# Cross attention and a top-2 mixture of experts on one core: routing inside the attention steps, rows scattered into a region per expert, tiles of 128 rows, outputs summed in DRAM

## The chip, the core and the metric

The kernel runs on one core of a Trainium2 chip. Its engines work side by side and meet only at semaphores: TensorE (PE) multiplies matrices, VectorE (DVE) and ScalarE (ACT) work on elements, GpSimd (POOL) works on elements and issues indirect DMAs, and SyncE (SP) issues most other DMAs. The metric is the device time of one execution in microseconds, lower is better. The kernel before took 1225.42 us, the median of three runs (1220.54 to 1228.93).

## The reference

There are B = 32 batches of S = 112 rows of D = 256 numbers. Each batch attends to a context of T = 375 rows with 16 heads of 16 columns; then each row passes through two of eight experts. Cut to what matters:

```python
x = x + attention(layernorm(x), ctx, ctx, mask)       # 16 heads, a mask of 112 x 375
h = layernorm(x)                                      # 3584 rows of 256
logits = h @ router_w.T + router_b                    # 8 experts
topk_vals, topk_idx = top_k(logits, 2)
topk_w = softmax(topk_vals)
for e in range(8):
    cw = sum(where(topk_idx == e, topk_w, 0))
    y = gelu(h @ w1[e].T + b1[e]) @ w2[e].T + b2[e]   # 256 -> 1024 -> 256
    out = out + y * cw
x = x + layernorm(out + h) * ln_w + ln_b
```

So 7168 (row, expert) pairs go through the experts. Products are formed from pairs of half-precision numbers (a high part and the remainder), three matmuls for one product.

## The kernel before, in words

The program is four blocks, one after another; at the end of each all engines meet and the semaphores are cleared.

**Attention block** (functions `attention_block`, `split_steps`). 35 steps, numbered -1 to 34 with the middle ones in a loop that runs on the chip; in step i the batch i + 1 is projected, the row maxima of batch i are found (`find_max`, L744 on PE, L577 on DVE), batch i - 1 attends (L756, L759, L771 on PE, the exponentials at L416 on ACT), batch i - 2 gets its output projection (L825), and batch i - 3 is normalised and its router logits are formed. Every engine has its own order of operations, written out by hand in 13 slots of a step. The three banks `sa` for the maxima are freed by DVE (L577), so PE waits there for DVE when that is late. The normalised rows go to a DRAM tensor `rows`. Beside this the weights of the experts are loaded, split in a high and a low part, the first layer's kept, the second's stored to DRAM (`w2_halves`).

**Routing block** (`route_block`). It starts when all logits are there. About 90 operations of DVE, each waiting for the one before, find the two best experts of every row, the place of every pair in a list sorted by expert (each expert padded to whole tiles of 256), and by one-hot matrices and matmuls the inverse lists `take` and `put`: which row each place takes, and where its result goes. The second layer's weights are loaded meanwhile (L936).

**Expert block** (`expert_block`, `expert_steps`). NT = 35 tiles of TS = 256 rows. POOL gathers the rows of tile i + 3 by indirect DMAs (L1168), PE transposes them (L1209, at the start of the step before the one that uses them), DVE splits them (L1298, L1302), PE multiplies by the first layer (L1241 to L1243, 48 matmuls of 256 columns into two banks `hb`), ACT applies the gelu (L1279), DVE splits the result (L1309, L1311), and one step later PE multiplies by the second layer (L1255 to L1257, 48 matmuls of 256 columns into `yb`). DVE adds the bias (L1323), and POOL scatters the 256 results to the tensor `y` (L1177), every pair to a place of its own. POOL also adds `ln_b` to the attention's result X, one batch in a step (L1189).

**Combine block** (`combine_block`). SP loads two results and the normalised row of every row (`y_read`, `row_loads`, 24 DMAs of 448 KB); ACT weights the second result, PE and POOL add, DVE adds the weighted first (L1475) and takes the statistics (L1489), POOL finds the root, ACT normalises, POOL multiplies by `ln_w`, and POOL or DVE adds X (L1508). SP stores the output in 8 DMAs.

Of the kernel before, what the change touches and what calls it, by code (L numbers as in the profile page):

```python
# [54 lines left out]
TS = 256  # L55
NT = (2 * B * S + E * (TS - 1)) // TS
NB = NT * TS // P
WIDTHS = (S, E, P, B, NB, NT * E)


def split_steps(eng, step):

    def edge(i):
        step(i, i % 2, i + 1 < B, 0 <= i < B, 1 <= i <= B, 2 <= i <= B + 1, i >= 3, i + 2 < B, i + 3 < B)
    for i in (-1, 0, 1, 2, 3, 4):
        edge(i)
    pairs = (B - 3 - 5) // 2
    with eng.Fori(0, pairs) as j:
        for u in range(2):
            step(j * 2 + (5 + u), 1 - u, True, True, True, True, True, True, True)  # L70
    for i in range(5 + 2 * pairs, B + 3):
        edge(i)
# [8 lines left out]
def attention_block(nc, sems, ctx, t, keep_all, rows, w2_halves):  # L81
# [5 lines left out]
    w2_halves = w2_halves.rearrange("k p b n -> b p k n")  # L87
    X, L = keep_all["X"], keep_all["logits"]
    w1h, w1l = (keep_all[n][:].rearrange("p e f d -> p (e f d)").rearrange("p (b n) -> p b n", b=B)
                for n in ("w1h", "w1l"))  # L90
    row_tiles = rows[1:1 + B * S, :].rearrange("(b s) n -> b s n", b=B)
# [59 lines left out]
    rstd2 = sb("rstd2", [S, 1], F32)  # L151
    shift2 = sb("shift2", [S, 1], F32)
    xn2 = sb("xn2", [S, 2, D], F32)
# [6 lines left out]
    w2_out = sb("w2_out", [P, 2, PIECE], F16)  # L160
# [19 lines left out]
    ones, keep_diag = borrow(S, P), borrow(S, S)  # L180
    stats1 = borrow(S, B, 6)

    sa = [ps(f"sa{k}", [P, 512], F32) for k in range(NA)]
# [14 lines left out]
    loaded = {n: sem("ld_" + n) for n in ("x0", "x", "w", "small", "mask_k", "wo", "fixed")}  # L198
    prep = sem("prep")
# [29 lines left out]
    n_stored = [sem(f"n_stored{u}") for u in range(2)]  # L229
# [23 lines left out]
    def _(sp):  # L253
# [14 lines left out]
        sp.dma_start(keep_all["fixed"][:], t["fixed"]).then_inc(loaded["fixed"], 16)  # L268

        def step(i, u, project, find, attend, output, norm, split_next, load_next):  # L270
# [6 lines left out]
            if attend:  # L277
# [4 lines left out]
                sp.dma_start(w2_halves[i - 1], w2_out[:]).then_inc(w_stored, 16)  # L282
# [32 lines left out]
            if norm:  # L315

                w = 1 - u
                sp.wait_ge(loaded["x"], 16)
                sp.wait_ge(n_made, i - 2)
                sp.dma_start(row_tiles[i - 3], xn2[:, w, :]).then_inc(n_stored[w], 16)  # L320

        sp.wait_ge(filled, 3)
        split_steps(sp, step)
        for u in range(2):
            sp.wait_ge(n_stored[u], 8 * B)
# [757 lines left out]
def expert_steps(eng, step):  # L1083
# [4 lines left out]
    for i in (-1, 0, 1, 2):  # L1088
        edge(i)
# [559 lines left out]
```

## Time and profile before

| | |
|---|---|
| median of three runs | 1225.42 us |
| profiled execution, its own time | 1225.27 us |
| its span, first to last instruction | 1223.3 us |
| PE busy | 1057.0 us (86%) |
| DVE busy | 847.8 us (69%) |
| ACT busy | 577.3 us (47%) |
| POOL busy | 426.8 us (35%) |
| data moved by DMA | 149.38 MB |

The profiled execution lies 0.15 us from the median, and 2.0 us of it are outside the span. The page of a profile gives shares of the whole span; this program has stages with different limits, so the busy time of each engine in each stage (a window of the span) is what is read first, then the waits in a stage, then the order of time around one place. A row of the order of time has its start, its duration, the engine, the line of the kernel, the operation and its operands, and in brackets the idle time before it with what ended that.

### The profile page before, as it was taken

To read this page: it belongs to the slowest core of one execution; us is meant where nothing else is said; L and a number is where in the kernel's file an instruction comes from. 1 tells how busy PE (TensorE), PEld (TensorE's weight loads), DVE (VectorE), ACT (ScalarE), POOL (GpSimd) and SP (SyncE) were. 2 spreads that over 40 slices of the span, in tenths; PEclk is the share of its full clock that TensorE was granted. 3 is DMA by queue.
4 is the path that set the end of the run, shared out by engine and by line. 5 is a ranking of instruction groups with operands and counts; after the bars stand their busy time and mean duration, and the time that the engine had idled before them with its cause. 6 is when DMAs were issued, how large, how long until landed. Compare 5 with 4: busy or idle time off the path is not lost. (4 is left out here: it accounts for less than half of the span.)

```text
span 1223.3 us, 32276 instructions
## 1 busy us (share of the span) xinstructions
PE 1057.0 (86%) x10438; PEld 772.1 (63%) x10439; DVE 847.8 (69%) x2500; ACT 577.3 (47%) x1243; POOL 426.8 (35%) x427
## 2 busy tenths in 40 slices
PE   1499999999999999999999414999999999999372
PEld 1255566666656666666666213888888888888251
DVE  5676778777777777777777594566666666666268
ACT  2456666666666666666666201333333333333143
POOL 3232323232323323232331043244444444442155
PEclk9699999999999999999999656999999999999777
DMA  9645556556565556555553342111111111120595
GB/s 226 149 141 148 152 160 171 146 171 163 152 168 148 164 147 169 155 171 156 165 139 104 118 168 79 41 52 45 45 47 51 48 46 43 51 51 28 122 226 156
DMA packets 131794, 149.38 MB, mean 122 GB/s; under 512 B 37333, under 2 KB 117538, under 8 KB 130594
## 3 DMA queue, kind: packets, MB, share of 16 engines
q1 hardware_dynamic: 124002, 130.06, 38.8%
q0 software_dynamic: 6720, 18.36, 4.8%
q10 hardware_dynamic: 1024, 0.35, 0.2%
q8 instruction: 27, 0.44, 0.2%
q14 instruction: 21, 0.17, 0.0%
HBM read 94.03 MB, written 54.35 MB: 121 GB/s over the span
## 5 line engine op out<-in xcount | busy, mean ns | idle before, releaser
L577 DVE CUSTOM_DVE_ANT_0 sa<-sa,mask_add 112x375 f32<-112x375 f32 x512 | 270.3, 569 | 42.5 <-PE sa L744 41.5
L416 ACT ACTIVATE pt<-sb 125x448 f32<-125x448 f32 x384 | 208.4, 543 | 123.5 <-PE sb L759 119.5
L1279 ACT ACTIVATE g<-hb,b 128x256 f32<-128x256 f32 x280 | 117.4, 470 | 269.2 <-PE hb L1243 269.2
L744 PE MATMUL sa<-stack 96*112 96x375 f16 x512 | 166.8, 346 | 27.6 <-DMA stack<-spill 21.2
L1241 PE MATMUL hb<-xt,w1h 128*128 128x256 f16 x560 | 153.6, 274 | 1.7 <-DVE xt L1302 1.7
L1242 PE MATMUL hb<-xt,w1h 128*128 128x256 f16 x560 | 153.7, 274 | 0.0
L1243 PE MATMUL hb<-xt,w1l 128*128 128x256 f16 x560 | 153.6, 274 | 0.0
L1255 PE MATMUL yb<-w2h,hh 128*128 x560 | 152.6, 273 | 0.0
L1256 PE MATMUL yb<-w2l,hh 128*128 x560 | 152.6, 273 | 0.0
L1257 PE MATMUL yb<-w2h,hl 128*128 x560 | 152.6, 273 | 0.0
L1309 DVE CAST hh<-g 128x512 f16<-128x512 f32 x140 | 67.2, 480 | 122.9 <-ACT g L1279 122.9
L756 PE MATMUL sb<-mb,sel 126*128 126x448 bf16 x384 | 136.8, 356 | 9.9 <-DMA mb<-neg_top 7.6
L1177 POOL DMA_INDIRECT y<-ys,put_now x70 | 74.4, 1063 | 197.3 <-DVE ys L1323 178.9
L771 PE MATMUL ot<-pt,vt 125*17 125x112 f32 x3072 | 142.5, 265 | 0.4 <-ACT pt L416 0.3
L350 POOL TENSOR_TENSOR ctl<-ct,cth 128x750 f16<-128x750 f32 x32 | 51.7, 1615 | 256.1 <-ACT cth L401 256.1
L759 PE MATMUL sb<-stack 96*128 96x224 f16 x768 | 137.6, 260 | 0.0
L744 PEld LDWEIGHTS sa<-stack 96*112 96x112 f16 x512 | 64.7, 129 | 71.1 <-issue 25.6
L1311 DVE TENSOR_TENSOR hl<-g,hh 128x512 f16<-128x512 f32 x140 | 102.6, 733 | 4.8
L759 PEld LDWEIGHTS sb<-stack 96*128 96x128 f16 x768 | 76.1, 99 | 46.9 <-issue 0.6
L771 PEld LDWEIGHTS ot<-pt,vt 125*17 125x17 f32 x3072 | 52.7, 95 | 70.3 <-issue 64.8
L1168 POOL DMA_INDIRECT xr<-rows,take_now x70 | 69.5, 993 | 46.7 <-issue 20.6
L365 POOL TENSOR_TENSOR qm<-qf,keep 128x448 f32<-128x448 f32 x32 | 36.2, 1130 | 113.8 <-ACT qf L439 113.8
(224 smaller groups left out, 2221.7 us busy)
## 6 DMA issues: line engine op xcount, KB each, us to landing
stack<-spill SPq DMA_DIRECT2D x192, 149.8 KB, 3.1
w_in<-in_w SPq DMA_DIRECT2D x32, 512.0 KB, 4.7
ct<-in_ctxT SPq DMA_DIRECT2D x32, 375.0 KB, 3.2
spill<-kh SPq DMA_DIRECT2D x64, 187.5 KB, 3.4
w_halves<-w_out SPq DMA_DIRECT2D x32, 256.0 KB, 3.3
spill<-qh SPq DMA_DIRECT2D x64, 112.0 KB, 2.4
y<-y SPq DMA_DIRECT2D x16, 448.0 KB, 12.9
spill<-kl SPq DMA_DIRECT2D x32, 187.5 KB, 3.4
```

Source lines behind the costliest of these rows:

```text
L416: nc.scalar.activation(pt[0:KC, n % 4, :], sbk[n % NS][0:KC, 0:HG * S], ACT.Exp, scale=SCORE_SCALE).then_inc(b_exp[n], 1)
L577: V.tensor_tensor_reduce(sa[h % NA][0:S, 0:T], sa[h % NA][0:S, 0:T], mask_add[:], 1.0, -3.0e38, ALU.add, ALU.max, top[:, u, h:h + 1]).then ...
L744: MM(sa[h % NA][0:S, 0:T], stack[:, u, h // 2, T + q:T + q + S], stack[:, u, h // 2, 0:T], start=True, stop=True).then_inc(a_scored[h], 1)
L756: MM(sbk[n % NS][:, 0:HG * S].rearrange("p (h s) -> p h s", h=HG), sel[:], mb[:, w, g * HG:(g + 1) * HG, c, :], start=True, stop=False)
L759: last = MM(sbk[n % NS][:, 2 * S * q:2 * S * (q + 1)], stack[:, w, 2 * g + q, KC * c:KC * c + P], stack[:, w, 2 * g + q, T:ROW], start=Fal ...
L771: last = MM(ot[32 * j:32 * j + DV, g * S:(g + 1) * S], vt[:, w, c, HG * g + j, :], pt[0:KC, n % 4, j * S:(j + 1) * S], start=(c == 0), sto ...
L1241: MM(out, w1h[:, e1, a, cols], xt[:, u, a, :], start=(a == 0), stop=False)
L1242: MM(out, w1h[:, e1, a, cols], xt[:, u, HALVES + a, :], start=False, stop=False)
L1243: last = MM(out, w1l[:, e1, a, cols], xt[:, u, a, :], start=False, stop=(a == HALVES - 1))
L1255: MM(out, hh[:, w, f, tok], w2h[:, e2, f, :], start=(f == 0), stop=False)
L1256: MM(out, hh[:, w, f, tok], w2l[:, e2, f, :], start=False, stop=False)
L1257: last = MM(out, hl[:, w, f, tok], w2h[:, e2, f, :], start=False, stop=(f == FC - 1))
```

## The change

It does six things.

1. **Routing moves into the attention steps.** Two batches at a time are routed, in the steps 6, 7, 8, ... 34: in the even ones DVE compares the logits (`compare_logits`), POOL orders the experts (`order_experts`, 11 small operations), DVE picks (`pick_experts`), PE counts ranks (`rank_rows`, 8 small matmuls) onto a running total `run`, DVE reads them (`read_ranks`); in the odd ones DVE places (`place_rows`), ACT normalises the two batches into `stage`, and POOL scatters `stage` by four indirect DMAs of 112 rows (`spread_rows`). A scattered row has 265 numbers: the row, the number of its home, and its weights for the eight experts. It goes to `xs`, where each expert has a region of 4096 rows. Batches 30 and 31 are routed at the start of the expert block, and batches 28 and 29 in the last step.
2. **The routing block is gone.** At the start of the expert block DVE makes a table of the expert and the first row of every tile, and SP fills the rest of each expert's last tile with rows of zeros (7 + 8 DMAs).
3. **Tiles have 128 rows**, NT = 63. SP loads a tile by one direct DMA from `xs` (L1202), into two buffers `xr`. POOL copies the home numbers and weights of a tile out of `xr` (`meta`, L1262); `load` waits for this copy and for the transpose before it fills the buffer again. There are four `hb` banks, each used for its own quarter.
4. **The second layer's matmuls**: the high and the low part of a weight lie side by side, so one matmul of 512 columns takes the place of two of 256, into two halves of a bank, which DVE adds in two operations.
5. **Outputs are summed in DRAM.** ACT multiplies a tile's result by its weights (L1400); POOL adds it by one indirect accumulating DMA (L1256) to `acc`, which the attention steps have set to the normalised rows. Each of these waits for the one before.
6. **The combine block is gone.** The expert block ends with 8 loads of `acc` (rows of one partition side by side) and the layer norm of 32 batches, in which no sums are formed.

The core of the diff:

```diff
-TS = 256
+TS = 128
...
+def rank_rows(nc, pe, r, c, q):
+
+    MM, both, ranks = nc.tensor.matmul, r["both"], r["ranks"]
+    pe.wait_ge(c["chain"], PICK // 2 * q + 7)
+    reached(pe, c["counted"], q)
+    for n, last in ((0, "before"), (1, "before"), (2, "all")):
+        MM(ranks[:, n, :], r["one"][:], r["run"][:], start=True, stop=False)
+        if n > 0:
+            MM(ranks[:, n, :], r["all"][:], both[:, 0, :], start=False, stop=False)
+        done = MM(ranks[:, n, :], r[last][:], both[:, min(n, 1), :], start=False, stop=True)
+    done.then_inc(c["ranked"], 2)
...
+                if n == 0 and pick:
+                    compare_logits(nc, dve, rt, rc, i - 6)
+                if n == 9 and pick:
+                    pick_experts(nc, dve, rt, rc, i - 6)
+                if n == 11 and pick:
+                    read_ranks(nc, dve, rt, rc, i - 6)
+                if n == (2 if not isinstance(i, int) or i < B + 2 else 11) and spread:
+                    place_rows(nc, dve, rt, rc, first_of(i))
...
+            if pick:
+                if isinstance(i, int) and i == 6:
+                    pool.wait_ge(router_set, 2)
+                pool.wait_ge(most_out, i - 4)
+                order_experts(nc, pool, rt, rc, i - 6)
+            if spread:
+                spread_rows(nc, pool, rt, rc, xs, first_of(i), first_of(i), filled, 6)
...
+        def load(i, u):
+
+            at = sp.value_load(tile_row[0:1, i:i + 1] if isinstance(i, int) else tile_row[0:1, bass.ds(i, 1)],
+                               min_val=0, max_val=E * ROOM + (E - 2) * TS)
+            if not isinstance(i, int) or i >= 2:
+                sp.wait_ge(turned, i - 1)
+                sp.wait_ge(meta_set, i - 1)
+            sp.dma_start(xr[:, u, :], xs[bass.ds(at, P), :]).then_inc(rows_in[u], 16)
...
+        def step(i, u, first, second, turn, more, bias):
+            w = 1 - u
+            if bias:
+
+                G.tensor_tensor(X[:, i - 3, :], X[:, i - 3, :], ln_b, ALU.add).then_inc(biased, 1)
+            if second:
+                made, stored = counted(i), counted(16 * (i - 1))
+                pool.wait_ge(norm_in, 32)
+                pool.wait_ge(y_scaled, made)
+                reached(pool, y_stored, stored)
+                G.tensor_copy(put_now[:], meta[:, w, 0:1].bitcast(U32)).then_inc(put_set, 1)
+                put = counted(i)
+                pool.wait_ge(norm_in, 32)
+                pool.wait_ge(put_set, put)
+                G.indirect_dma_start(acc, bass.IndirectOffsetOnAxis(ap=put_now[:], axis=0), ys[:, w, :], None,
+                                     compute_op=ALU.add).then_inc(y_stored, 16)
+            if turn:
+                landed = counted(by_parity(i + 1, w))
+                pool.wait_ge(norm_in, 32)
+                pool.wait_ge(rows_in[w], landed)
+                G.tensor_copy(meta[:, w, :], xr[:, w, D:XROW]).then_inc(meta_set, 1)
...
+                    both = yb[w][:].rearrange("p (k d) -> p k d", k=K)
+                    if f == 0:
+                        MM(both, hh[:, w, f, :], w2[:, e2, f, :, :], start=True, stop=False)
+                    last = MM(yb[w][:, 0:D], hl[:, w, f, :], w2[:, e2, f, 0, :], start=False, stop=False)
+                    if f > 0:
+                        last = MM(both, hh[:, w, f, :], w2[:, e2, f, :, :], start=False, stop=(f == FC - 1))
...
+            if second:
+                act.wait_ge(meta_set, i)
+                act.wait_ge(y_out, i)
+                nc.scalar.mul(ys[:, w, :], ys[:, w, :], meta[:, w, bass.ds(e2 + 1, 1)]).then_inc(y_scaled, 1)
```

How the order of the instructions moves, at two places.

POOL, one step of the expert block's loop, before (`xr` are the gathered rows, `ys` the results of a tile):

```order
L1168 DMA xr<-rows,take_now 128x256 x2
L1189 ISA
L1189 TENSOR_TENSOR X<-X,ln_b 112x256
L1157 REGISTER_ALU
L1177 DMA y<-ys,put_now 16129x256 x2
```

and now (`r_stage` holds `ln_b` there):

```order
L1246 TENSOR_TENSOR X<-X,r_stage 112x256
L1240 ISA
L1252 COPY put_now<-meta 128x1
L1256 DMA acc<-ys,put_now 3712x256
L1240 ISA
L1262 COPY meta<-xr 128x9
```

The gather of a later tile, which stood ahead of the scatter on POOL, is gone; a copy out of the newly loaded tile stands behind the scatter of the tile two before it.

PE, the end of an even step of the attention, before (`ot` collects the heads' outputs, L858 transposes a normalised batch):

```order
L771 MATMUL ot<-pt,vt 17x112 x4
L858 MATMUL sa<-ident,xn 128x112 x2
L771 MATMUL ot<-pt,vt 17x112 x8
L756 MATMUL sb<-mb,sel 128x448
```

and now:

```order
L1053 MATMUL sa<-ident,xn 128x112 x2
L966 MATMUL ot<-pt,vt 17x112 x4
L232 ISA
L235 MATMUL sa<-r_run,r_one 112x8
L238 MATMUL sa<-r_both,r_before 112x8
L235 MATMUL sa<-r_run,r_one 112x8
L237 MATMUL sa<-r_both,r_all 112x8
L238 MATMUL sa<-r_both,r_before 112x8
L235 MATMUL sa<-r_run,r_one 112x8
L237 MATMUL sa<-r_both,r_all 112x8
L238 MATMUL sa<-r_both,r_all 112x8
L966 MATMUL ot<-pt,vt 17x112 x4
```

Eight small matmuls, three of them of single precision (`r_one`), stand between the last two groups of the attention's value products.

## Rows read from the trace of the kernel before

**Rows 1.** Busy time by stage: PE, PEld, DVE, ACT, POOL, clock, DMA share, GB/s

```profile
45.00:675.00 630.00, 608.63 (x6596) 386.18 (x6595) 480.28 (x1665) 409.57 (x875) 190.15 (x186) 0.99 0.55 153
...
750.00:1139.00 389.00, 387.00 (x3496) 344.16 (x3496) 243.74 (x484) 117.39 (x280) 164.65 (x166) 0.99 0.15 45
...
1148.00:1223.00 75.00, 33.28 (x112) 23.34 (x112) 48.27 (x159) 27.72 (x60) 36.98 (x47) 0.73 0.87 198
```

**Rows 2.** In order of time: where the blocks end and begin

```profile
692.46 0.17 DVE L669 SCALAR_TENSOR_TENSOR logits<-sa,rb 112x8 f32<-112x8 f32 x1 [0.83 <-PE sa L696]
...
694.22 1.96 SPq L936 DMA_DIRECT2D w2h<-w_halves  x4
...
750.58 0.39 PE L1241 MATMUL hb<-xt,w1h 128*128 128x256 f16 x1 [1.71 <-DVE xt L1302]
...
1138.55 0.27 PE L1257 MATMUL yb<-w2h,hl 128*128 x1
```

**Rows 3.** PE's waits in the attention: us in total, times, longest

```profile
PE sa L744 <- DVE top L577: 5.3, 8, 0.9
```

**Rows 4.** In order of time: PE in one attention step

```profile
302.20 0.21 PE L694 MATMUL pj<-xth,wh 128*128 128x112 f16 x1
302.25 0.21 PE L695 MATMUL pj<-xtl,wh 128*128 128x112 f16 x1
...
312.67 0.35 PE L756 MATMUL sb<-mb,sel 126*128 126x448 bf16 x1
312.87 0.36 PE L759 MATMUL sb<-stack 96*128 96x224 f16 x2
...
315.46 1.12 PE L825 MATMUL pj<-wo,att 128*112 128x256 f32 x4
```

**Rows 5.** In order of time: a DVE operation on 128 elements

```profile
703.46 0.28 DVE L1008 TENSOR_TENSOR count<-count 112x128 f32<-112x128 f32 x1
```

**Rows 6.** In order of time: a POOL operation on 256 elements

```profile
310.30 0.73 POOL L383 TENSOR_TENSOR X<-X,bo_all 112x256 f32 x1
```

**Rows 7.** In order of time: the turn from one expert tile to the next

```profile
880.79 0.60 PE L1209 MATMUL tb<-ident3f,xr 128*128 128x128 f32 x4
...
881.30 0.43 DVE L1309 CAST hh<-g 128x512 f16<-128x512 f32 x1 [1.20 <-ACT g L1279]
881.77 0.69 DVE L1311 TENSOR_TENSOR hl<-g,hh 128x512 f16<-128x512 f32 x1
...
883.02 0.76 DVE L1323 SCALAR_TENSOR_TENSOR ys<-yb,b 128x256 f32<-128x256 f32 x2
...
880.43 0.84 ACT L1279 ACTIVATE g<-hb,b 128x256 f32<-128x256 f32 x2 [1.78 <-PE hb L1243]
...
884.57 1.00 POOL L1177 DMA_INDIRECT y<-ys,put_now  x1 [5.48 <-DVE ys L1323]
885.88 1.14 POOL L1177 DMA_INDIRECT y<-ys,put_now  x1 [0.30 <-issue]
```

**Rows 8.** ACT and PE weight loads: out<-in, count, busy us, mean ns, idle before

```profile
L465 ACT ACTIVATE vt<-pj 125x256 f32<-125x256 f32 x31 | 11.8, 380 | 0.4 <-PE pj L696 0.4
L1241 PEld LDWEIGHTS hb<-xt,w1h 128*128 x540 | 52.8, 98 | 5.8
```

**Rows 9.** In order of time: four short ACT operations

```profile
303.00 1.45 ACT L439 ACTIVATE qf<-pj,bq_par,parity 128x112 f32<-128x112 f32 x4 [0.92 <-PE pj L696]
```

**Rows 10.** DMAs by line: KB each and us from issue to landing

```profile
w2l<-w_halves SPq DMA_DIRECT2D x4, 1024.0 KB, 15.7
...
out<-y SPq DMA_DIRECT2D x8, 448.0 KB, 3.5
...
y<-ys,put_now POOLq DMA_INDIRECT x70, 2.6
...
ident_c<-in_ident SPq DMA_DIRECT2D x1, 49.0 KB, 1.7
```

**Rows 11.** A group of the combine block: count, busy us, mean ns, idle before

```profile
L1475 DVE SCALAR_TENSOR_TENSOR y<-y,cw,zb 112x256 f32<-112x256 f32 x28 | 13.0, 471 | 29.5 <-PE zb L1429 25.2 <-DMA y<-y 4.2
```

More of the change, by code:

```diff
@@ L78, in reached, with first_of, route_buffers @@
         eng.wait_ge(sem, count)
-def attention_block(nc, sems, ctx, t, keep_all, rows, w2_halves):
+def first_of(i):
+    return i - 6 if isinstance(i, int) and i % 2 == 0 else i - 7
+def route_buffers(sb, ps):
+    bank = ps("sa2", [P, 512], F32)
+    r = {"bank": bank, "ranks": bank[0:S, 448:448 + 3 * E].rearrange("p (n e) -> p n e", n=3)}
+    for name, shape, dt in (("rstd2", [S, B, 1], F32), ("shift2", [S, B, 1], F32), ("home", [S, B, 1], I32),
+                            ("before", [S, S], BF16), ("all", [S, S], BF16), ("one", [1, S], F32), ("run", [1, E], F32),
+                            ("lower", [S, E, E], F32), ("which", [S, K, 2 * E], F32), ("first", [1, E], F32),
+                            ("logits", [S, 2, E], F32), ("part", [S, 2, E // 2], F32),
+                            ("most", [S, 2, 1], F32), ("above", [S, 2, E, E], F32), ("level", [S, 2, E, E], F32),
+                            ("gap", [S, 2, E], F32), ("weight", [S, 2, E], F32), ("order", [S, 2, E], F32),
+                            ("pick", [S, K, 2, E], F32), ("both", [S, 2, E], BF16), ("kept", [S, 2, E], F32),
+                            ("sum", [S, 2, 1], F32), ("share", [S, 2, 1], F32), ("prod", [S, 2, K, E], F32),
+                            ("place", [S, 2, K], F32), ("slot", [S, 2, K], U32), ("stage", [S, 2, XROW], F32)):
+        r[name] = sb("r_" + name, shape, dt)
+    return r
@@ new lines, in weigh, with stage_rows @@
+def weigh(nc, act, r, c, q):
+    act.wait_ge(c["chain"], PICK // 2 * q + 1)
+    nc.scalar.activation(r["weight"][:], r["gap"][:], ACT.Exp).then_inc(c["weighed"], 2)
+def stage_rows(nc, act, r, c, X, q, b):
+    reached(act, c["spread"], 32 * q)
+    reached(act, c["rows_in"], 16 * q)
+    for n in range(2):
+        last = nc.scalar.activation(r["stage"][:, n, 0:D], X[:, b + n, :], ACT.Identity, scale=r["rstd2"][:, b + n, :],
+                                    bias=r["shift2"][:, b + n, :])
+    last.then_inc(c["staged"], 2)
@@ new lines, in _ @@
+        load(0, 0)
+        load(1, 1)
+        sp.wait_ge(c["rows_in"], 32)
+        sp.dma_start(ln_b, t["ln_b"].to_broadcast([S, D])).then_inc(norm_in, 16)
+        sp.dma_start(ln_w, t["ln_w"].to_broadcast([S, D])).then_inc(norm_in, 16)
+        def step(i, u, first, second, turn, more, bias):
+            if more:
+                load(i + 3, 1 - u)
+        expert_steps(sp, step)
+        sp.wait_ge(y_stored, 16 * NT)
+        sums = acc[0:B * S, :].rearrange("(s b) d -> s b d", b=B)
+        for n in range(B // LB):
+            sp.dma_start(rows[:, n * LB:(n + 1) * LB, :], sums[:, n * LB:(n + 1) * LB, :]).then_inc(sum_in[n], 16)
@@ new lines, in finish @@
+        def finish(n):
+            for b in group(n):
+                pool.wait_ge(scaled, b + 1)
+                G.tensor_tensor(rows[:, b, :], rows[:, b, :], X[:, b, :], ALU.add).then_inc(final_pool, 1)
+        pool.wait_ge(y_stored, 16 * NT)
+        G.memset(minus_half, -0.5).then_inc(half_set, 1)
+        pool.wait_ge(half_set, 1)
+        root(0)
+        for n in range(2, NG):
+            root(n - 1)
+            scale(n - 2)
+            if EDGES[n - 1] <= BY_POOL:
+                finish(n - 2)
@@ L1198, in _ @@
+        root(LAST)
+        scale(LAST - 1)
     @block.tensor
@@ L1510, in _, with finish @@
[L1510 to L1517 removed]
+        def finish(n):
+            for b in group(n):
+                dve.wait_ge(scaled, b + 1)
+                V.tensor_tensor(rows[:, b, :], rows[:, b, :], X[:, b, :], ALU.add).then_inc(final, 1)
+        dve.wait_ge(biased, B)
+        look(0)
+        look(1)
```

887 lines of the change are left out of this document (383 added, 504 removed).

## The prediction

> **What bounds the kernel now.** I read the busy time by stage first. In the attention PE is busy 608.6 of 630 us, at a clock of 0.99, in the expert stage 387.0 of 389, and in the combine stage 33.3 of 75, where the DMA share is 0.87 and DVE has 48.3 us of work [rows 1]. So two stages run at PE's pace, and the last one at that of DMAs and DVE. The order of time gives the seams: the last attention work ends at 692.6, the first expert matmul starts at 750.6, the last ends at 1138.8, and the span at 1223.3 [rows 2]. That is A = 692.6, R = 58.0 for routing, X = 388.2 for experts, C = 84.5 for the rest. Each part of the change touches one of the four.
>
> **A, the attention.** Removed: one DMA a step, off every path. Added for two batches on PE: five half-precision matmuls of 8 columns and three of single precision. Small half-precision matmuls follow each other by 0.05 us, and a group of four single-precision passes on 256 columns takes 1.12 us, 0.28 a pass [rows 4]. With two passes each I get from 5 x 0.05 + 6 x 0.05 = 0.55 to 0.25 + 6 x 0.28 = 1.9 us, and take 0.6, because 8 columns are nearer the short rows. PE has no room for them, so they count in full. DVE gets two comparisons of 128 elements, 0.28 each [rows 5], behind the first maxima of an even step. PE already waits for DVE there, eight times, up to 0.9 us [rows 3], so I let 0.5 of that 0.56 show on PE (bounds: 0, if it fits the slack; 1.9, with all ten added DVE operations at 0.17 to 0.28). Together 1.1 us for each of 14 pairs: **+15** (0 to +50). POOL's eleven small operations and four scatters take about 9 us of two steps; POOL is busy 190 of 630 us [rows 1], which covers them, and if not, PE waits in `rank_rows` (a rival).
>
> At the end nothing covers them. Step 33's four scatters at 1.3 us (884.57 to 885.88 [rows 7]) stand ahead of step 34's root, on which the last normalisation waits: +3. Batches 28 and 29 then need POOL's chain (a 256-element operation takes 0.73 [rows 6], small ones I put at 0.3), ranks, places, four scatters of 5.2 us and a landing of 2.6 [rows 10], while the last logits take some 4: **+13** (8 to 20). A becomes 720.6.
>
> **R, to the first expert matmul.** The 58 us of dependent DVE work go. What comes: 1.6 us to change blocks (692.6 to 694.2 [rows 2]); comparison, ordering, ranks and places about 6; then four scatters and landing, 0.8 + 5.2 + 2.6 = 8.6, beside the tile table of DVE (some 25 operations, 6 us) and SP's 8 fills with an address read each, 1 us apiece and a landing, which end later, about 19 after the block's start; then a tile's load 2.1, address 0.6, transposes and split 1.2. R = **25** (20 to 33). The second layer's weights, eight loads whose later four landed after 15.7 us [rows 10], are needed one step later and are hidden; they cost only if they slow the small DMAs, inside the bounds. First matmul at 745.6.
>
> **X, the experts.** First PE's own work for a tile of 128, D. Two transposes: half of 0.60 less the overlap, 0.25 [rows 7]. 48 matmuls of 128 columns: the 112-column row gives 0.049 [rows 4], at 2.4 GHz 16 columns more are 0.0067, so 0.0555 each, 2.66. Eight of 512 and eight of 256 columns: 448 columns take 0.20 [rows 4], so 0.215 + 0.109, 2.6. D = 5.5; 63 tiles would be 347 against 388. The Trainium skill, "TensorE: Matmul & The Clock Gate", section on the back-to-back issue gap, says that a stream of weight load and matmul pairs sustains about 81 ns a matmul at 128 columns. By that D would be 6.7, and the rows at 0.049 with the same 128 x 128 weights speak against it, though only in runs of twelve.
>
> But a buffer's round trip is longer than D. Tile i + 3 goes into the buffer of tile i + 1; its load waits for POOL's copy of tile i + 1's home numbers; that copy stands behind the scatter of tile i - 1 on POOL; the scatter waits for the result that PE finishes at the end of step i. And PE needs tile i + 3 at the start of step i + 2. Call L the time from the end of step i to that landing, step by step:
> - the last gelus and DVE's last split are still ahead of the result: the last first-layer matmul ends 0.33 before the step's end, + 0.13, + two gelus 0.78 (a 256-column pair 0.84 [rows 7], four 112-column ones 1.45 [rows 9]), + split 0.29 + 0.42 (half-size of 0.43 and 0.69 [rows 7]), + 0.25 for DVE's expert number: 1.65
> - two bias operations, each 0.42 (two overlapped ones 0.76 [rows 7]): 2.5
> - ACT's scaling 0.38 [rows 8] and its wait: 3.0
> - POOL's copy: 3.3; the scatter starts 0.79 after its release (883.78 to 884.57) and takes 1.0 [rows 7]: 5.1
> - POOL's second copy: 5.3; SP: 5.4
> - the load of 136 KB: between 1.7 and 2.6 [rows 10], I take 2.1: L = 7.5, with PE's own start 7.6.
>
> A stalled step starts at S, ends at S + D, and step + 2 can't start before S + D + L, so two tiles take D + L: T = (5.5 + 7.6) / 2 = **6.55 us a tile**. Both ends: 6.2 (load 1.7, each copy 0.1) and 7.3 (small operations at their full-size price, D at 5.9). About 60 tiles go at T, 393, and the first and last steps and the cold clock take 17: X = **410** (388 to 457), 22 more than before. PE would be idle 1 us in each tile, for its load. DVE, 5.3 us a tile, and ACT fit under 6.55.
>
> **C, the end.** From the last matmul: bias, scaling, copy, scatter 5.1, landing 2.6 and something for the addition, 8.5; first load of `acc` 3.5 [rows 10]: 12. Then DVE: 48.3 us of the combine stage less 32 sums at 0.47 [rows 1, 11], 33; the waits for loads and for POOL's roots between them I put at a tenth more, 37. Store and end 4.7, as now from DVE's end. C = **54** (46 to 62), 31 less.
>
> **Sum.** 692.6 + 15 + 13 + 25 + 410 + 54 = 1209.6, with 2.0 outside the span 1212 us, against the profiled execution's own 1225.3 (the median is 1225.4): 1.1% faster. The changes are large, +28, -33, +22 and -31, and nearly cancel.
>
> **Rivals.**
> 1. *The buffer isn't what waits*: the load comes in time, PE sets the pace, D = 5.5. For it: only if the chain above has a step too many. X is 60 x 1.05 less: 1149. 18%.
> 2. *Accumulating DMAs decide* (slower). Each waits for the one before: landing + copy + start, 1.1 + landing. The plain scatter lands in 2.6 [rows 10], 3.7 in all, so it decides from a landing of 5.5 us; an addition in place of a write may well take longer. With 6.5, T = 7.6, 60 x 1.05 more: 1275. Nothing in the trace shows an addition's price. 10%.
> 3. *Routing delays the attention*: POOL's or DVE's chain comes too late for `rank_rows`, PE waits there 2.5 us in each pair: +35, 1247. Against it, POOL idles two thirds of the stage. 14%.
> 4. *Weight loads set the pace* of the 48 short matmuls: a load takes 98 ns [rows 8] and is covered by 109 ns of columns now, not by 55. At 98 each D = 7.5, T = 7.6: 1275; with half of it showing 1244. The twelve rows at 0.049 speak against it. 8%. The figure of 81 ns in the Trainium skill, "TensorE: Matmul & The Clock Gate", would look like this.
>
> The forecast keeps 50%. The range holds four fifths: from 1158, which leaves out most of rival 1, to 1260, which takes in rival 3 and the longer T and leaves out most of 2 and 4. A measurement of this kernel tells about 1% from no change. Faster by over 1% (under 1213): 28 of the forecast's 50, all 18 of rival 1, 46%. Within 1%: 17 of the forecast, 5 of rival 3, 3 of rival 4, 25%. Slower: 29%.
>
> **What would show it.** T: the transposes of the tiles 6.5 us apart, PE idle before each second or every one of them for the DMA that loads `xr`, that load issued just behind POOL's copy; if PE is not idle there, rival 1, and if POOL waits for its own last scatter, rival 2. A: the steps of the attention 0.5 us longer, with more PE waits for DVE at the maxima; waits in `rank_rows` would be rival 3. Matmuls of 128 columns at 0.055 apart; at 0.08 or more, rival 4. R: the first expert matmul 25 us behind the attention's end, with SP's fills ending last. C: 54 us from the last expert matmul. What would break the sum most is T: 0.1 us of it is 6 us.

## The result, and the profile after

The changed kernel takes 1360.6 us (median of four runs, 1352.8 to 1364.3) against 1223.0 before, 1.1105 times as long (95% interval 1.1066 to 1.1144). Forecast were 1212 us and 1.1% faster; 1360 is 100 us above the range. The profiled execution took 1352.8 us, its span is 1351.0.

By the seams that the prediction used (the views of [rows 1, 2], of the kernel after):

```profile
45.00:675.00 630.00, 606.73 (x6493) 391.17 (x6492) 484.58 (x1741) 405.92 (x883) 285.12 (x397) 0.99 0.56 160
735.00:757.00 22.00, 2.22 (x11) 2.02 (x11) 6.67 (x30) 2.48 (x4) 7.85 (x19) 0.50 0.97 394
757.00:774.00 17.00, 0.00 (x1) 0.01 (x1) 0.00 (x0) 0.20 (x1) 0.00 (x0) 0.50 0.78 222
776.00:1284.00 508.00, 416.47 (x4152) 300.90 (x4152) 318.35 (x750) 184.52 (x565) 149.59 (x217) 0.92 0.20 32
1300.00:1351.00 51.00, 0.00 (x0) 0.00 (x0) 44.66 (x130) 13.32 (x26) 31.52 (x40) 0.50 0.44 126
```

```profile
720.53 0.23 PE L889 MATMUL sa<-rw,xt 128*112 128x8 f16 x1
...
726.01 0.94 POOL L181 DMA_INDIRECT xs<-r_stage,r_slot  x1 [0.30 <-issue]
735.16 0.26 SPq L1177 DMA_DIRECT2D steps<-in_fixed  x1
...
775.96 0.28 PE L1340 MATMUL hb<-xt,w1h 128*128 128x128 f16 x1 [1.27 <-DVE xt L1465]
...
1284.51 0.38 PE L1356 MATMUL yb<-w,steps 128*128 x1
```

| | before | forecast | after | off |
|---|---|---|---|---|
| A, to the last logits | 692.6 | 720.6 | 720.7 | 0 |
| R, to the first expert matmul | 58.0 | 25 | 55.3 | +30 |
| X, the experts | 388.2 | 410 | 508.9 | +99 |
| C, the rest | 84.5 | 54 | 66.1 | +12 |
| span | 1223.3 | 1209.6 | 1351.0 | +141 |

In the expert stage PE is busy 416 of 508 us, at a granted clock of 0.92, where it was busy 387 of 389 before. Most of the loss lies there: X is 121 us longer, the whole span 128. One tile and what follows it (order of time, the rows of PE, then DVE, ACT and POOL):

```profile
954.59 0.44 PE L1307 MATMUL sa<-ident3f,xr 128*128 128x128 f32 x2 [0.43 <-DMA xr<-xs]
...
960.44 0.38 PE L1356 MATMUL yb<-w,steps 128*128 x1
963.20 0.43 PE L1307 MATMUL tb<-ident3f,xr 128*128 128x128 f32 x2 [2.38 <-DMA xr<-xs]
...
954.96 0.42 DVE L1474 TENSOR_TENSOR steps<-g,steps 128x256 f16<-128x256 f32 x1
955.96 0.42 DVE L1483 SCALAR_TENSOR_TENSOR ys<-yb,b 128x256 f32<-128x256 f32 x1 [0.57 <-issue]
956.42 0.42 DVE L1486 SCALAR_TENSOR_TENSOR ys<-yb,ys 128x256 f32<-128x256 f32 x1
...
957.04 0.51 ACT L1400 ACTIVATE ys<-ys,meta 128x256 f32<-128x256 f32 x1 [2.44 <-DVE ys L1486]
958.42 1.14 ACT L1394 ACTIVATE g<-hb,b 128x128 f32<-128x128 f32 x4 [0.88 <-issue]
...
957.67 0.18 POOL L1252 COPY put_now<-meta 128x1 uint32<-128x1 uint32 x1 [5.34 <-ACT ys L1400]
958.62 1.59 POOL L1256 DMA_INDIRECT acc<-ys,put_now  x1 [0.77 <-POOL put_now L1252]
959.64 0.78 POOL L1262 COPY meta<-xr 128x9 f32<-128x9 f32 x1
```

The round trip of the prediction is there: PE ends a step at 954.2, its result is scaled at 957.6, the scatter starts at 958.6, POOL's copy ends at 960.4 and the tile lands at 963.2, where PE has waited 2.4 us. L is 9.0 here, from 954.16 to 963.20, instead of 7.6. But a second thing stands in these rows: ACT's first gelu of a tile is at 958.42, though PE had made its input by 955.5; it stood behind the scaling (957.04), which had waited 2.44 us for DVE, whose last split and two bias operations were still to be done. The late gelus come back into L: the last split of the next tile starts at 963.10, 2.3 us after PE ended its step at 960.8, and L is 10.6 there:

```profile
963.10 0.43 DVE L1474 TENSOR_TENSOR steps<-g,steps 128x256 f16<-128x256 f32 x1
971.38 0.44 PE L1307 MATMUL sa<-ident3f,xr 128*128 128x128 f32 x2 [1.94 <-DMA xr<-xs]
```

And the interval between two scalings is 8.1 us, as much as a tile takes: the transposes run from 777.2 (second tile) to 1270.1 (last), 8.08 us a tile. Which of the two loops sets the pace?

### The profile page after: what moved, and what is told of

It is laid out like the page before. It is cut to its first block and busy times, and to the rows that moved or that the text cites. A ratio compares the mean times of both kernels' runs of the same rounds, so it can differ in the third digit from the quotient of the medians.

```text
span 1351.0 us, 37638 instructions
## 1 busy us (share of the span) xinstructions
PE 1075.9 (80%) x11094; PEld 724.9 (54%) x11095; DVE 907.4 (67%) x2845; ACT 645.5 (48%) x1543; POOL 513.6 (38%) x742
## 5 line engine op out<-in xcount | busy, mean ns | idle before, releaser
L1394 ACT ACTIVATE g<-hb,b 128x128 f32<-128x128 f32 x504 | 153.5, 365 | 191.5 <-PE hb L1342 88.0
L1340 PE MATMUL hb<-xt,w1h 128*128 128x128 f16 x1008 | 214.5, 232 | 1.3 <-DVE xt L1465 1.3
L1341 PE MATMUL hb<-xt,w1h 128*128 128x128 f16 x1008 | 213.4, 230 | 0.0
L1342 PE MATMUL hb<-xt,w1l 128*128 128x128 f16 x1008 | 213.2, 230 | 0.0
L1472 DVE CAST steps<-g 128x256 f16<-128x256 f32 x252 | 97.5, 387 | 137.3 <-ACT g L1394 137.2
L1356 PE MATMUL yb<-w,steps 128*128 x441 | 178.4, 405 | 0.0
L1354 PE MATMUL yb<-w,steps 128*128 x504 | 146.3, 291 | 0.1
L1474 DVE TENSOR_TENSOR steps<-g,steps 128x256 f16<-128x256 f32 x252 | 126.4, 502 | 8.7
L1341 PEld LDWEIGHTS hb<-xt,w1h 128*128 x1008 | 105.0, 104 | 47.8 <-issue 12.5
L1340 PEld LDWEIGHTS hb<-xt,w1h 128*128 x1008 | 104.8, 104 | 36.7 <-issue 16.6
L1256 POOL DMA_INDIRECT acc<-ys,put_now x63 | 99.9, 1586 | 49.5 <-POOL put_now L1252 48.0
L1342 PEld LDWEIGHTS hb<-xt,w1l 128*128 x1008 | 104.6, 104 | 0.3
L1400 ACT ACTIVATE ys<-ys,meta 128x256 f32<-128x256 f32 x63 | 32.0, 508 | 151.4 <-DVE ys L1486 151.4
```

Source lines behind the costliest of these rows:

```text
L1340: MM(out, w1h[:, e1, a, cols], xt[:, u, a, :], start=(a == 0), stop=False)
L1341: MM(out, w1h[:, e1, a, cols], xt[:, u, HALVES + a, :], start=False, stop=False)
L1342: last = MM(out, w1l[:, e1, a, cols], xt[:, u, a, :], start=False, stop=(a == HALVES - 1))
L1354: last = MM(yb[w][:, 0:D], hl[:, w, f, :], w2[:, e2, f, 0, :], start=False, stop=False)
L1356: last = MM(both, hh[:, w, f, :], w2[:, e2, f, :, :], start=False, stop=(f == FC - 1))
L1394: last = nc.scalar.activation(g[:, n % 2, k * TS:(k + 1) * TS], hb[n][:, k * TS:(k + 1) * TS], ACT.Gelu, bias=b1[:, e1, 2 * n + k:2 * n + ...
```

## Experiments

**B** is the theory of the prediction: the round trip of two buffers, T = (D + L) / 2. **C** is its rival: ACT's order, in which the scaling of tile i - 1 stands ahead of the gelus of tile i + 1, closes a loop of its own (scaling, gelus, splits, bias, scaling). All ratios are to the kernel before on the same chip. There were three chips: the kernel before took 1247.5 us on the first (x_early, x_four, x_late, x_four_late), 1251.2 on the second (x_plain, a_twice, r_last, s_1280) and 1224.8 to 1226.5 on the third (the others). The kernels whose attention is that of the changed one reached the expert block at 747.1 to 749.7 us on the first two and at 737.6 to 741.9 on the third, which is about 10 us for 21 to 26 of the kernel before. So ratios of different chips compare only to about 1% (an estimate from these numbers). What is read beside them is X in the trace, from the first to the last expert matmul, which does not show this: it is 383.7 us in x_four_late and in free_plain, on two chips. The changed kernel run a second time, as a base:

> The changed kernel as it is, beside the other runs on one chip, as their base. All theories: 1.11 times the kernel before, 8.1 us a tile.

1.1106 (1.1055 to 1.1157): the same. X is 515.6 us, where it was 508.9.

### What sets a tile's time

Early copy (label x_early): POOL copies ahead of the scatter.

```diff
                 G.tensor_copy(put_now[:], ...)
+            if turn: ... G.tensor_copy(meta[:, w, :], xr[:, w, D:XROW])
                 G.indirect_dma_start(acc, ...)
-            if turn: ... G.tensor_copy(meta[:, w, :], xr[:, w, D:XROW])
```

> POOL's copy of a new tile's home numbers stands ahead of the scatter instead of behind it; nothing else moves. A tile takes 8.1 us on average in the changed kernel, and the load that PE waits for is issued right behind that copy, which waits for the scatter's start (0.77 us after the release) and for 1.0 us of its issue. Theory B (the round trip of the two xr buffers alone sets the pace, T = (D + L) / 2): L falls by 1.8 us, T by 0.9, the kernel by about 54 us, to 1299. Theory C (ACT's order: the scaling of a tile stands ahead of the next tile's gelus, and the loop scaling, gelus, splits, bias, scaling takes 7.4 us by itself): T can fall only to 7.4, the kernel by 42 us at most. If accumulating DMAs bound (rival 2 of the prediction): no change.

Measured 1.0647 (1.0603 to 1.0690), 4.1% less than the changed kernel by the ratios. In the trace X is 471.1 us, 38 less. The tiles take 7.96 us in the loop in which POOL also adds `ln_b` (8.34 in the changed kernel) and 7.09 in the one without (7.97); the average over all tiles is 7.45 instead of 8.08. That is 0.6 us a tile, less than the 0.9 of B and near the 0.7 that C's floor of 7.4 leaves, though the second loop goes below that floor.

Four places (x_four): `meta` has four slots, the copy is first in its step, the loops have four steps.

```diff
-    meta = sb("meta", [P, 2, 1 + E], F32)
+    meta = sb("meta", [P, 4, 1 + E], F32)
...
+            if turn: ... G.tensor_copy(meta[:, (v + 1) % 4, :], xr[:, w, D:XROW])
             if bias: ...
             if second: ... G.indirect_dma_start(acc, ...)
```

> Four places for the home numbers instead of two, and the loops unrolled by four steps instead of two, so that POOL's copy stands first in its step and no longer waits for any scatter of its own step or for ACT's scaling. The load is then released some 5 us earlier. Theory B: the buffer no longer binds, T becomes PE's own 6.0 us, the kernel falls by 2.1 x 60 = 125 us to 1228. Theory C: T stops at 7.4 us, set by ACT's order, the kernel falls by about 42 us to 1311, PE no longer waits for the load at a step's start but for DVE's splits or ACT's gelus. Accumulating DMAs (each waits for the one before, landing 3.8 us and 1.0 to start): floor at 4.8 us a tile, not seen in either case.

Measured 1.0686 (1.0645 to 1.0727), with X at 473.0: no more than the early copy. The waits of PE for `xr` are gone (none is left among the long ones); in their place PE waits inside a step, and a tile takes 8.05 and 6.94 us. This is C's case; its waits (engine, tile, line, who was waited for: us in total, times, longest), stretch 850 to 1050:

```profile
ACT ys L1404 <- DVE ys L1491: 61.0, 25, 2.5
ACT g L1398 <- DVE steps L1479: 44.6, 44, 1.9
...
ACT g L1398 <- issue: 24.9, 25, 1.3
PE yb L1356 <- DVE steps L1479: 24.2, 25, 1.6
```

Late scaling (x_late): only ACT's order.

```diff
                     last.then_inc(h_gelu[n], 1)
+                    if n == 1 and second and not (isinstance(i, int) and i == 1):
+                        scale(i - 1)
             if second:
-                nc.scalar.mul(ys[:, w, :], ys[:, w, :], meta[...]).then_inc(y_scaled, 1)
```

> Only ACT's order: the scaling of a tile stands behind the second of the four pairs of gelus of the next tile instead of ahead of them. Buffers and POOL as in the changed kernel. Theory B: the load still waits for the scatter, and the scatter for the scaling, which comes at about the same time or up to 1 us later; T 8.1 to 8.6, the kernel the same to 30 us slower. Theory C alone (buffers do not bind): T falls to 6.0 to 6.5, the kernel by 95 us or more.

Measured 1.2837 (1.2787 to 1.2887): much slower, 12.2 us a tile. Neither theory said so, and B's loop accounts for it once the order is read again: the load of a tile now waits, through copy and scatter, for a scaling that stands in the middle of the step before its own, and PE transposes that tile at the start of the step. The round trip holds one tile instead of two. PE's wait, of this kernel:

```profile
959.42 0.68 PE L1307 MATMUL tb<-ident3f,xr 128*128 128x128 f32 x2 [4.50 <-DMA xr<-xs]
```

Both (x_four_late):

> Both: four places with the copy first, and ACT's scaling behind the second pair of gelus. If B and C together are all that holds PE back in the expert stage, T = 6.0 us, PE idle under 3%, the granted clock back at 0.99, and the kernel near 1228. If something else binds (accumulating DMAs, POOL), T stays above 6.5 and the profile names what PE waits for.

Measured 0.9963 (0.9936 to 0.9990): 10.3% less than the changed kernel by the ratios. X is 383.7 us, 125 less, as forecast. A tile takes 6.08 us in both loops. The same stretch (busy by engine, clock, DMA share, GB/s), of the changed kernel and then of this one:

```profile
850.00:1050.00 200.00, 163.45 (x1577) 116.87 (x1577) 134.35 (x288) 70.97 (x217) 67.26 (x97) 0.91 0.20 32
```

```profile
850.00:1050.00 200.00, 198.17 (x2167) 145.66 (x2164) 156.22 (x396) 99.21 (x297) 88.86 (x125) 1.00 0.27 44
```

```profile
951.99 0.22 PE L1343 MATMUL hb<-xt,w1h 128*128 128x128 f16 x1
952.04 0.22 PE L1344 MATMUL hb<-xt,w1h 128*128 128x128 f16 x1
952.10 0.22 PE L1345 MATMUL hb<-xt,w1l 128*128 128x128 f16 x1
...
955.80 0.51 ACT L1393 ACTIVATE ys<-ys,meta 128x256 f32<-128x256 f32 x1 [0.35 <-issue]
```

PE is busy 198 of 200 us at full clock, and ACT's scaling waits for nothing but its own address. So B and C both held, at nearly the same period: taking B away alone left C, taking C away alone made B worse, and only both together gave the 2 us a tile. The last rows also say what D is: the 128-column matmuls follow each other by 0.055, as forecast, and the step is 6.08.

### What the accumulating DMA costs

Plain scatter (x_plain): `compute_op=ALU.add` left out, so that the two results of a row are not summed.

> The scatter of a tile's results overwrites its target in DRAM instead of adding to it; everything else, waits included, as in the changed kernel (the sums are left out of the computation). In the changed kernel the accumulating DMA lands in 3.8 us and takes 1.58 us to issue; the plain scatter before landed in 2.6 and took 1.0. Rival 2 (the accumulation decides): T falls by 1 us a tile or more, the kernel by 60 us. Buffer and ACT order decide: only the issue time can show, 0 to 0.6 us in the round trip of two tiles, so 0 to 18 us for the kernel.

Measured 1.0593 (1.0545 to 1.0641), 4.6% less by the ratios; X is 468.3 us, 41 less, with 7.7 and 7.2 us a tile. That is more than the 0 to 18 us given to the loops of buffers and ACT, and less in the tiles than rival 2's 1 us each. The loop of rival 2 is still not what binds: in the changed kernel POOL, ahead of each addition, waits for ACT's scaling, as seen above (5.34 us) and in 113.8 of the 200 us from 850 to 1050, not for the addition before. Its rows, beside those of 957.67 to 959.64 above:

```profile
959.22 0.18 POOL L1252 COPY put_now<-meta 128x1 uint32<-128x1 uint32 x1 [4.83 <-ACT ys L1400]
960.18 1.01 POOL L1256 DMA_INDIRECT acc<-ys,put_now  x1 [0.78 <-POOL put_now L1252]
961.20 0.30 POOL L1262 COPY meta<-xr 128x9 f32<-128x9 f32 x1
961.47 0.63 POOL L1246 TENSOR_TENSOR X<-X,r_stage 112x256 f32 x1
```

The addition lengthens not only its own issue (1.59 against 1.01) but also the two POOL operations behind it: the copy takes 0.8 us on average against 0.3, the addition of `ln_b` 1.32 against 0.63, and DVE's splits beside them are longer too. The load of `xr` lands in 2.5 against 2.1. Of this L holds 0.9 us: the copy ends 1.80 us after the scatter's start against 1.32, and the load is 0.4 longer. That is 0.45 us a tile of the 0.6 to 0.8 measured. The rest is not itemised; DVE's casts (0.45 us on average against 0.37) and splits (0.58 against 0.55) stand in C's loop. The landing itself, 3.8 us, decides nothing; rival 2's point was 5.5. The same edit where no load waits for the scatter (free_plain):

> x_four_late with the scatter that overwrites instead of adding (the sums are left out of the computation). In the changed kernel the same edit was worth 4.6% (x_plain). If that was the accumulating DMA's longer issue, copy and landing inside the round trip of a buffer, then nothing is left of it where the loads no longer wait for the scatter: T stays at 6.1 us, the kernel changes by less than 0.5%. If the accumulation costs by itself (DMA queues, memory, POOL's work beside DVE's), 2% or more are left.

Measured 1.0017 (0.9992 to 1.0042). The ratio is 0.5% above that of x_four_late, which ran on another chip; X is 383.7 us in both. So in the expert stage nothing is left of it, and the addition's price there is one of latency, paid only by who waits behind it.

### The start of the experts

Weights last (r_last): the four loads of the second layer's weights wait for the fills.

```diff
-        fetch(0)
-        fetch(1)
         weigh(nc, act, r, c, 0)
         stage_rows(nc, act, r, c, X, 0, B - 2)
-        fetch(2)
-        fetch(3)
+        act.wait_ge(filled, 16 * (2 * E - 1))
+        act.wait_ge(c["spread"], 64)
+        for q in range(4): fetch(q)
```

> The four loads of the second layer's weights (8.4 MB) are issued only when the fills and the last scatters have landed, instead of at the block's start. Theory W (SP's fills are slow because the weights' packets fill the queues: the seven first took 16.7 us to issue and 23 us to land): the fills then take about 3.5 us and 10.4 us for the eight with address reads, and the first expert matmul comes 22 to 25 us after the block's start instead of 41. The second layer then waits for the weights, some 21 us after they are issued, so the kernel as a whole gains nothing or loses up to 10 us. Theory S (SP's address reads and waits are slow by themselves): the first expert matmul stays at 35 us or more and the kernel loses about 20 us.

Measured 1.1043 (1.0999 to 1.1088). The chain of waits (start, us, what), of the changed kernel, whose block starts at 735.2:

```profile
742.03 2.50 SPq L1186
744.57 5.95 SPq L1186
750.56 6.25 SPq L1186
```

and with the weights last, whose block starts at 747.6:

```profile
754.42 0.45 SPq L1186
754.91 0.46 SPq L1186
...
764.83 1.81 DMA xs<-ys
```

Theory W holds. The first tile's load is issued 19.8 us after the block's start (19 were forecast) instead of 36.7, and the seven fills take 3.3 us to issue instead of 16.7. But that load then travels beside the weights and takes 9 us, so that the first matmul came at 31 us instead of 41. By the ratio the kernel gained 0.6%, within what the intervals can tell from nothing, and the traces show no gain: the last expert matmul ends 556.1 us after the block's start, against 549.7 and 556.8 in the two runs of the changed kernel. What took the 10 us back is seen at the third tile. Its load waits for POOL's first copy, that copy for `ln_w`, and this small load, issued at 769.5 behind the weights, took 22.1 us; the third tile's load left only at 792.16.

A quarter first (best): x_four_late, with `fetch(0)` at the start and the others when two tiles have landed.

> x_four_late, and the weights of the second layer in another order: a quarter of them (the first two experts) is loaded at the block's start, the other three quarters only when the first two tiles have landed; PE waits for the first quarter in step 1 and for the rest in step 2. Theory W (the weights' traffic holds the fills and the first tiles back): the first expert matmul comes 25 to 30 us after the block's start instead of 41, and 5 to 8 us of that are lost again at step 2, so 5 to 10 us less than x_four_late (ratio to the kernel before 0.988 to 0.992 instead of 0.996). If the weights merely move the wait from the fills to step 2, as in r_last: the same as x_four_late.

Measured 0.9998 (0.9977 to 1.0020), by the ratio no better than x_four_late, which ran on another chip. The first matmul did come at 27 us, and PE waited 6.9 at the third tile for its load. From the block's start to the end of the last expert matmul it is 419.1 us in the trace, against 425.4 in x_four_late and 424.3 in free_plain: 5 to 6 of the 14 us seem to stay, as theory W had it, but x_four_late was not run beside it and the ratios can't confirm so little. Then with the three quarters behind `ln_w` and `ln_b` too (best2):

> The kernel called best, with the last three quarters of the weights issued only when ln_w and ln_b have landed too. In best PE waited 6.9 us at the second tile for a load that stood behind POOL's first copy, which waits for ln_w and ln_b, and these stood behind the weights. If that was what ate the gain of the earlier start: the wait is gone, 5 to 8 us less than best, ratio about 0.994. If the weights themselves are what is waited for: the wait moves to step 2 and the kernel stays at 1.000.

Measured 1.0004 (0.9984 to 1.0025): PE's wait is 5.0 instead of 6.9 and nothing is gained over best (418.9 us from the block's start to the last matmul, against 419.1). The third tile's load meets the 6.3 MB in either case. Whatever the order, 8.4 MB at some 400 GB/s take 21 us, and what is small and urgent stands beside them.

Wider rows (s_1280): a scattered row of 1280 bytes.

> A scattered row has 320 numbers, 1280 bytes, instead of 265, 1060 bytes; the rest of a row is zeros. In the changed kernel POOL issues its last scatter of the attention block at 726 us and the block ends at 735, with the DMA engines nearly idle, so a scatter seems to take 7 us to land, where one of 1024-byte rows took 2.6. Theory U (a row's length that is no multiple of 64 bytes is what takes long): the block ends 4 to 5 us earlier after its last scatter, the kernel is 5 to 10 us faster. Theory V (the length is not the cause; the queue or the block's end is): no change, or up to 5 us slower by 20% more bytes.

Measured 1.1045 (1.1001 to 1.1090). From the start of POOL's last scatter (751.28) to the block's start (760.48) it is 9.2 us, as in the changed kernel (726.01 to 735.2). Theory V: the row's length is not the cause of this wait. It is not the rows' data either: in the changed kernel the DMA engines move nothing from 729 us on (share 0.00 in the window 730:735). What makes a block's end wait 8.2 us behind the four scatters stays open. The wider rows seem to cost something elsewhere: the last output projection starts at 733.2, against 720.4 in r_last and 721.7 in x_plain on the same chip. The changed kernel was not run there, so the ratio does not show what the whole change of width is worth.

### The attention

Rank matmuls twice (a_twice), the list of groups in `rank_rows` written twice:

> The eight small matmuls that count the ranks are issued twice, with the same operands and results. If each set counts in full on PE in the attention, as its 1.4 us in the trace says (three groups of two single-precision passes, 0.29 us each, and five half-precision ones), 14 pairs and the block's end make +20 to +22 us. If PE has slack there, or if what the attention lost (21 us over 23 steps) comes from DVE or POOL, +0 to +5.

Measured 1.1351 (1.1300 to 1.1401), and the expert block starts at 790.0, 41 and 42 us later than in x_plain and r_last on the same chip (749.0 and 747.6): twice what was expected. The granted clock (the third column from the end) tells why: with the set twice, and then in the changed kernel:

```profile
620.00:640.00 20.00, 20.00 (x206) 13.54 (x206) 13.55 (x51) 10.95 (x25) 6.07 (x15) 0.91 0.49 127
...
700.00:720.00 20.00, 18.87 (x181) 11.93 (x182) 14.34 (x52) 11.68 (x26) 8.38 (x14) 0.91 0.42 125
```

```profile
620.00:640.00 20.00, 19.94 (x214) 13.33 (x212) 14.79 (x55) 12.38 (x28) 8.98 (x17) 1.00 0.58 173
```

In 25 windows of 20 us from 200 to 700 the changed kernel has 1.00 in each; with sixteen small matmuls in a row instead of eight, 12 are below, about one for each pair of steps. In finer windows the set runs from 630.3 to 633.1, the clock is 1.00 up to 634, then 0.62 and 0.53 in 634:636 and 636:638, and 1.00 again: behind the sixteen small matmuls (2.8 us) the granted clock fell to the lower level. What the 12 windows lack of full clock adds up to 21 us, and 14 more sets at 1.4 are 20. So about half of the 41 us is PE's own work and half is clock. Then one single-precision matmul of 24 columns in place of three of 8 (a_once):

```diff
-        MM(ranks[:, n, :], r["one"][:], r["run"][:], start=True, stop=False)
+        if n == 0:
+            MM(ranks, r["one"][:], r["run"][:].unsqueeze(1).to_broadcast([1, 3, E]), start=True, stop=False)
```

> The running totals are added to the three groups of ranks by one single-precision matmul of 24 columns instead of three of 8; same sums, six small matmuls instead of eight, and two of the three single-precision ones gone. In the trace each of those takes 0.29 us of PE. If PE's own time counts in full, 15 pairs save 0.58 us each, 8 to 9 us: ratio to the kernel before 1.104 instead of 1.111. In a_twice the attention grew by 41 us where the doubled set itself was 20, and the granted clock fell once a step: if the changed kernel's own clock is already touched by these matmuls, more than 9 us are saved. If the attention's loss comes from DVE or POOL and not from PE's matmuls: under 3 us.

Measured 1.1000 (1.0960 to 1.1041), 1.0% less than 1.1106, some 13 us with an interval that holds 9. Between the projections at 200 and at 690 us the attention takes 482.3 instead of 489.9 us. PE's own time counts in full. Both kinds of gain in one kernel (best3):

> best2 and a_once together: the sum of the two gains, ratio 0.985 to 0.990 if each holds; about 1.000 if neither does.

Measured 0.9929 (0.9900 to 0.9959): 1217.1 us beside 1224.8 for the kernel before. It is 0.7% below the kernel before, and short of the 1.0 to 1.5% expected of the two gains together. Of all the kernels here it has the lowest ratio; that of x_four_late, 0.9963 on another chip, is too near to be told from it.

### The last stage

POOL light (c_light): its multiplications and additions on one column, which leaves out most of that work.

```diff
-                G.tensor_tensor(rows[:, b, :], rows[:, b, :], ln_w, ALU.mult).then_inc(scaled, 1)
+                G.tensor_tensor(rows[:, b, 0:1], rows[:, b, 0:1], ln_w[:, 0:1], ALU.mult).then_inc(scaled, 1)
```

> In the last stage POOL's multiplications by ln_w and its additions of X work on one column of a batch instead of 256 (that part of the normalisation is left out). In the changed kernel DVE's stage from the first landed load to its last operation took 46 us where I had put 37; its operations on 112x4 and 112x6 numbers took 0.65 us beside POOL's work and 0.17 without, its additions of X 1.05 on average against 0.35. Theory P (POOL's work slows DVE's): these fall back to 0.17 and 0.35, the stage is 10 to 14 us shorter, and so is the kernel. Rival (DVE waits for its loads and for POOL's results, or the small operations are long by themselves): 0 to 4 us.

Measured 1.0915 (1.0864 to 1.0965). From the last expert matmul to the end it is 51.5 us instead of 65.8 in the base run. Groups of DVE in the stage, in the base run and then here (count, busy, mean ns):

```profile
L1521 DVE TENSOR_TENSOR w1h<-w1h,X 112x256 f32<-112x256 f32 x18 | 12.1, 737 | 0.0
...
L1512 DVE TENSOR_SCALAR steps<-steps 112x6 f32<-112x6 f32 (+1 forms) x6 | 2.9, 491 | 0.2
```

```profile
L1521 DVE TENSOR_TENSOR w1h<-w1h,X 112x256 f32<-112x256 f32 x18 | 6.3, 417 | 0.0
...
L1512 DVE TENSOR_SCALAR steps<-steps 112x6 f32<-112x6 f32 (+1 forms) x6 | 1.0, 171 | 0.2
```

Theory P holds. DVE does the same 130 operations in 29.8 us instead of 44.6, so the 14.3 us are its own busy time and not waits. An operation of six numbers takes 0.17 us, and 0.65 where it falls beside one of POOL's. The Trainium skill, "SBUF — State Buffer", section on the two separate sides of SBUF, says that the port pair DVE and GpSimd share is a lock: of a GpSimd operation and a DVE operation of certain kinds (two inputs in SBUF, or a mode that uses both ports) the one that starts first holds it for its whole instruction, and the other waits. The traces agree as far as they show it: 0.65 is near POOL's own 0.75 for a batch, whatever the size of DVE's operation.

## Why the prediction was wrong

- **A** was right as a sum, 720.7 against 720.6, but not part by part. PE's set of rank matmuls takes 1.4 us, not 0.6 (each single-precision one 0.29, between the 0.10 and the 0.56 of the two prices I had, and about three times what I took); the last output projection is 23.6 us later than before, where +15 was put for all steps. 14 sets are 20 us of it, and PE's waits for DVE at the maxima grew from 5.3 to 10.2. That the sum came out to 0.1 us is luck. The tail to the last logits cost 4.5. What I had put into that tail at 13, the last four scatters and their landing, comes after the logits, so it was counted in A and missing in R.
- **R** has two missed steps. From the last logits to the block's start there are 14.5 us (scatters to 727.0, then 8.2 to the block's start), where only a change of blocks of 1.6 was left. And "the second layer's weights ... are hidden; they cost only if they slow the small DMAs, inside the bounds" was the wrong one: they made 36.7 us out of 19.8 (r_last), and 17 more than 25 is outside the bounds of R, 20 to 33. The 19 for the fills alone was right.
- **X**: D was 6.08, not 5.5 (0.6 us in the gaps between the groups of a step, which the sum of issue intervals left out). L was 9.0 at the tile shown, not 7.6 (and the first item of the 7.6 adds up to 1.54, not 1.65): DVE's read of the expert number 0.57 for 0.25, the scaling 0.51 for 0.38, the scatter and the copy behind it end 1.8 us after the scatter's start where 1.2 stood, from there to PE's start 2.8 for 2.3. (6.1 + 9.0) / 2 gives 7.5, an estimate of what the round trip would do alone; no run shows it alone. The other step that failed is one for which the sum had no term: "DVE, 5.3 us a tile, and ACT fit under 6.55". Their work fits, their order does not: bias and scaling stood between the gelus of one tile and the next and closed a loop that alone takes 6.9 to 8.1 us (x_four; 7.45 on average). So either mistake alone would have put a tile near 7.5 instead of 6.55, and together they gave 8.08, as the late gelus also lengthen L (10.6 at the next tile). While PE waited, the granted clock was 0.92 on average, and 1.00 where the waits were gone (x_four_late). A step of PE took 6.8 us in the first loop instead of 6.08; how much of that is clock and how much is waits inside the step no run tells apart.
- **C**: the loads start 10.9 us after the last matmul, not 8.5, as the last two additions follow each other by 4.7 and the last takes 3.8 to land; and DVE needs 46 us, not 37, because of POOL beside it (c_light takes 15 of the 46 away).
- The rivals: 1 did not occur; x_four_late makes it occur, at 6.08 a tile, 384 us for X, hardly shorter than the 388 before. 2 is refuted as a loop, but the addition costs 41 us of X (4.6% by the ratios) through latency. 3 did not occur: in the attention no matmul of `rank_rows` stood waiting for another engine (in the last step one started 0.80 us late, put to "issue"). 4 is refuted: 0.055 between matmuls of 128 columns, where the Trainium skill, "TensorE: Matmul & The Clock Gate", section on the back-to-back issue gap, has 81 ns for a stream; by it D would have been above 6.7 even without gaps.

## What to carry to other kernels

Where a buffer's release hangs on a result, write the loop out from every engine's order, ACT's and DVE's too, and not only from PE's: a small operation that waits (here a scaling) ahead of work that is ready costs its whole wait. Two loops of nearly equal period hide each other, so one repair shows only part of the gain (38 us of 125) or makes it worse; move both before judging. Small urgent DMAs and a bulk load do not start together without the small ones paying, even on another queue. And price a small operation by a small one of its own kind and precision, not by a nearer count of columns.

## What the runs showed of the hardware

- An accumulating indirect DMA of 128 rows of 1024 bytes took 1.59 us on POOL and landed in 3.8; the plain one 1.01 and 2.4. The POOL copy right behind it took 0.8 instead of 0.3.
- A fill of 132 KB issued beside 8.4 MB on another engine's queue landed after 16 to 24 us (3.2 with the weights last), and SP stood up to 6.25 us in issuing one.
- Behind the sixteen small rank matmuls (2.8 us) TensorE's granted clock fell from its upper to its lower level, about once for each pair of steps; behind the eight of the changed kernel (1.4 us) it stayed up.
- A block that ended with four indirect scatters let the next one start 8.2 us after the last of them, at 1060 and at 1280 bytes a row.
